# Issuing the fp32 projections of an attention step in four column tiles

## The edit

The k, q1, q and output projections issue, for each half of 512 tokens, four matmuls whose stationary operand is 32 columns of the weight and whose output is 32 partitions. The v projection does it for each of its eight blocks of 128 tokens, with 32 tokens as stationary operand and the 128 columns of the weight moving. Operands, results, waits and increments stay as they were.

```diff
             def project(g, pair, use, w, src):
                 region = claim(pe, g, pair, use)
                 for half in range(2):
-                    last = pe.matmul(region[:, half, :], w, src[:, 512 * half:512 * half + 512], start=True, stop=True)
+                    for c in range(4):
+                        last = pe.matmul(region[32 * c:32 * c + 32, half, :], w[:, 32 * c:32 * c + 32],
+                                         src[:, 512 * half:512 * half + 512], start=True, stop=True)
                 last.then_inc(s["ring_full"], 1)
...
                     for k in range(NB):
-                        last = pe.matmul(region[:, k // 4, 128 * (k % 4):128 * (k % 4) + 128],
-                                         xv[:, 128 * k:128 * k + 128], w_v[:, :], start=True, stop=True)
+                        for c in range(4):
+                            last = pe.matmul(region[32 * c:32 * c + 32, k // 4, 128 * (k % 4):128 * (k % 4) + 128],
+                                             xv[:, 128 * k + 32 * c:128 * k + 32 * c + 32], w_v[:, :], start=True, stop=True)
                     last.then_inc(s["ring_full"], 1)
...
                     for half in range(2):
-                        last = pe.matmul(region[:, half, :], w_o[:, 0:D], ctx_t[:, (g - 1) % 2, 0, 512 * half:512 * half + 512], start=True, stop=True)
+                        for c in range(4):
+                            last = pe.matmul(region[32 * c:32 * c + 32, half, :], w_o[:, 32 * c:32 * c + 32],
+                                             ctx_t[:, (g - 1) % 2, 0, 512 * half:512 * half + 512], start=True, stop=True)
                     last.then_inc(s["ring_full"], 1)
```

## The computation

```python
x = x + attn(layernorm(x))                      # 16 heads of 8
x = x + cell(layernorm(x))                      # six nodes, 8 heads of 16
# one node of the cell, 128 x 128 weights, fp32
q = ew[c, 0] * (nodes[in_q] @ We[eq] + be[eq])
k = ew[c, 1] * (nodes[in_k] @ We[ek] + be[ek])
v = ew[c, 2] * (nodes[in_v] @ We[ev] + be[ev])
nodes[c] = act_w[c] * mha(q, k, v, Wq[c], Wk[c], Wv[c], Wo[c]) + q
# mha: softmax(qh kh^T / sqrt(dh)) vh per head, then @ wo
```

## Where the time went without the edit

| what | before |
|---|---|
| time, median of 3 | 3351.62 us (3350.63 to 3353.87) |
| the profiled execution, and its span | 3350.09 us, 3348.3 us |
| busy: TensorE, VectorE, ScalarE | 94%, 82%, 67% of the span |
| chain that ended last, by engine | PE 85%, DVE 7%, issue 4%, ACT 2% |
| chain, lines of the projections | L690 6%, L708 2%, L724 2% |
| VectorE's row maximum (L1144) | 2048 of 1219 ns |
| weight load, mean of one | L769 (128x32 f32) 110 ns |

### One profiled run, no edit

How to read it: one execution, slowest core, us unless ns; L and a number is a source line. 1 busy time by engine, 2 the same in 40 slices (tenths; PEclk the granted TensorE clock), 3 DMA queues, 4 the chain that set the end, 5 groups by cost and what they waited for, 6 DMA issues and landing times.

```text
span 3348.3 us, 109004 instructions
## 1 busy us (share of the span) xinstructions
PE 3151.8 (94%) x42733; PEld 1251.1 (37%) x42733; DVE 2745.8 (82%) x2714; ACT 2247.9 (67%) x4321; POOL 761.3 (23%) x618
## 2 busy tenths in 40 slices
PE   4799999999999999999999999999999999999984
PEld 3133434334343333434333343434434333433321
DVE  7888878878888788888888888888888888888842
ACT  0067767766677676767777677777767777777674
POOL 1212212222022222112222221222222122222111
PEclk7699999999999999999999999999999999999997
DMA  8533344253443443445434344443433444444201
GB/s 191 126 75 71 84 93 107 61 115 83 89 104 91 100 92 82 101 87 109 104 94 84 93 86 93 103 108 90 105 81 90 96 87 109 100 98 79 56 30 34
DMA packets 172426, 308.08 MB, mean 92 GB/s; under 512 B 36762, under 2 KB 67118, under 8 KB 171694
## 3 DMA queue, kind: packets, MB, share of 16 engines
q1 hardware_dynamic: 171886, 300.59, 40.9%
HBM read 203.99 MB, written 96.49 MB: 90 GB/s over the span
## 4 chain that ended last, share of the span: by engine, by line
PE 85%; DVE 7%; issue 4%; ACT 2%; DMA 1%; SPq 0%; DVEq 0%; ACTq 0%
PE sc L745 25%; PE ring L756 25%; PE acc L769 24%; PE ring L690 6%; DVE mx L1144 5%; PE ring L708 2%; PE ring L724 2%; ACT probs L845 1%; DMA xt<-rest_t 1%; DVE xhat L1108 0%; PE ring L734 0%; DMA res_sb<-resid 0%; DVE stats L1089 0%; ACT L852 0%; ACT L845 0%
## 5 line engine op out<-in xcount | busy, mean ns | idle before, releaser
L845 ACT ACTIVATE probs<-sc 128x512 f32<-128x512 f32 x4096 | 2154.1, 602 | 873.1 <-PE sc L745 864.5
L1144 DVE TENSOR_REDUCE mx<-ring 128x1 f32<-128x1024 f32 x2048 | 2426.1, 1219 | 357.6 <-PE ring L756 357.1
L745 PE MATMUL sc<-q_aug,k_aug 99*32 99x512 bf16 x16384 | 1277.5, 384 | 61.3 <-issue 38.5
L756 PE MATMUL ring<-k_aug,q_aug 96*32 96x512 bf16 x16384 | 1277.6, 388 | 47.9 <-DVE mx L1144 38.7
L769 PE MATMUL acc<-probs,v_sb 128*32 128x512 f32 x8192 | 1067.4, 596 | 0.7 <-ACT ctx_t L864 0.7
L745 PEld LDWEIGHTS sc<-q_aug,k_aug 99*32 99x32 bf16 x16384 | 416.6, 95 | 1155.1 <-ACT probs L845 888.6
L756 PEld LDWEIGHTS ring<-k_aug,q_aug 96*32 96x32 bf16 x16384 | 424.8, 97 | 451.5 <-DVE mx L1144 117.5
L363 POOL CAST msp<-mx 128x32 bf16<-128x32 f32 x64 | 13.3, 209 | 1398.2 <-DVE mx L1144 1398.2
L769 PEld LDWEIGHTS acc<-probs,v_sb 128*32 128x32 f32 x8192 | 248.4, 110 | 213.5 <-ACT ctx_t L864 9.7
L905 POOL TENSOR_TENSOR ctx_t<-ctx_t,rden_b 128x2048 f32<-128x2048 f32 x32 | 146.4, 4574 | 729.6 <-DMA rden_b<-rdens 729.6
L984 DVE TENSOR_SCALAR q<-ring,w_a 128x1024 f32<-128x1024 f32 x62 | 79.6, 1284 | 45.7 <-PE ring L690 45.7
(11 more groups left out here) (118 smaller groups left out, 951.9 us busy)
## 6 DMA issues: line engine op xcount, KB each, us to landing
k_aug<-parts_k SPq DMA_DIRECT2D x384, 128.0 KB, 6.2
q_aug<-parts_q SPq DMA_DIRECT2D x384, 128.0 KB, 6.7
parts_k<-ksp SPq DMA_DIRECT2D x32, 768.0 KB, 4.2
parts_q<-qsp SPq DMA_DIRECT2D x32, 768.0 KB, 3.6
resid<-q SPq DMA_DIRECT2D x32, 512.0 KB, 2.8
xv<-xt SPq DMA_DIRECT2D x32, 512.0 KB, 4.9
res_sb<-resid SPq DMA_DIRECT2D x32, 512.0 KB, 5.9
rden_b<-rdens SPq DMA_DIRECT2D x256, 64.0 KB, 2.3
```

The lines of the kernel that those rows point to most:

```text
L745: last = pe.matmul(sc[32 * c:32 * c + 32, i % 3, :], k_aug[0:KM, g % 2, h, 128 * kc + 32 * c:128 * kc + 32 * c + 32], q_aug[0:KM, g % 2, h ...
L756: last = pe.matmul(region[32 * c:32 * c + 32, half, :], q_aug[0:KR, par, h, 128 * qb + 32 * c:128 * qb + 32 * c + 32], k_aug[0:KR, par, h, ...
L845: act.activation(probs[:, n % PRING, j, :], sc[:, i % 3, :], ACT.Exp).then_inc(s["exp_done"], 1)
L1144: dve.tensor_reduce(mx[:, u // 32, u % 32 // 4, u % 4:u % 4 + 1], region, AX.XY, ALU.max).then_inc(free, 1)
```

## Timing with the edit

Change in run time: +0.85%.

The changed kernel takes 3378.47 us (median of 5 runs, 3377.82 to 3391.71) against 3351.62 us before (median of 5, 3348.72 to 3357.25). The ratio is 1.0085, 95% interval 1.0067 to 1.0104: slower by 0.85%, or 28 us.

What follows compares the result with a forecast made beforehand. TensorE's stream was taken to bound the steps: 36 us from four projections a step plus 7 us from v, 43 us, less 2 us for ring waits, gave 3351.6 - 41 = 3310 us, 8 times in 10 between 3299 and 3334.

Steps and rivals of the forecast that it cites:

- a gain of 41 us: Whole kernel: 36 us from k, q1, q and output projections plus 7 us from v, together 43, less 2 for ring waits.
- what a projection holds TensorE for counts nearly in full: All steps: TensorE's stream bounds them, VectorE mostly waits, so shorter projections shorten the kernel; 43 us before ring waits.
- the time of a projection beyond its streaming, 0.31 us: k projection: 2.03 us held against 1.72 streamed; about 30 steps times 4 times 0.30 us gives 36 us.
- The doubt: v projection: 64 short matmuls might no longer hide weight loads, 110 ns of load in series with 107 ns of streaming.
- the 1.75 to 2.1 that were given: v projection: expected us in column tiles against 2.09 before, 0.0 to 0.33 saved 31 times, say 7 us.
- The named way to a slower kernel: v projection: serial weight loads make it 3.5 us, 1.4 more per step, kernel 3361 us; slower by over 0.2%: 0.07.
- The waits for ring regions: VectorE loses waiting time that it has, so only 2 us was taken off the 43 us gain.

Runs made afterwards that it cites:

- run 480: Not a run's label: in the changed kernel's stalls TensorE had run 480 to 521 records from the start of the earlier packet to the stop; 3378.47 us.

## Afterwards

### Why the prediction was wrong

The prediction was 3310 us, in a range of 3299 to 3334; the kernel took 3378.47 against 3351.62.

**The main cause.** The prediction forecast a gain of 41 us from "what a projection holds TensorE for counts nearly in full". The failing step was to price a projection only by how long its matmuls hold TensorE, and to take for granted that the stream is there to be run: the 192 instructions that a step gains were put at nothing. TensorE's instructions are brought by DMA in packets of 16 KB, some 246 instructions each by the counts of the two pages. With 192 more in a step of about 2,830, TensorE now reaches the end of a block twice in every two steps while the packet with the next block is held up by twelve 128 KB loads of keys and queries. It stops for 0.8 to 2.2 us, in the middle of a projection or among matmuls that the change did not touch, and goes on 1.3 to 1.8 us after the late packet has landed, in all 18 stalls of nine loop passes. The two stalls cost 1.57 and 1.47 us a pair of steps, measured against the same stretches of the same kernel with those loads cut to a sixteenth, where neither stall is left: 30 us over the ten pairs of the program's second loop (steps 9 to 28). When the projections were left at full width and as many instructions were added around them by cutting other matmuls in two, the stalls came in the same stretches, and the kernel took 3429.25 us against 3361.69 for the kernel before beside it. So it is the supply of instructions and not the tiled projection that stops TensorE. The page of the Trainium skill "Runtime: NRT & Kernel Launch", section "Instruction fetch mechanics", says that instructions come in blocks of 16 KiB, 256 instructions, and that crossing a boundary is "mostly hidden". The stalls lie 7 x 256 records of TensorE apart, which agrees with the block; hidden they are not when loads fill the DMA engines.

The stalls are not the whole miss. Without them a pair of steps would have taken 192.95 us against 193.56 before, 6 us less over the ten pairs: of the 2.1 to 2.2 us that the projections of a pair gained, 1.07 us went behind the loop's branch and 0.41 us into a wait for GpSimd, both told below.

**The gain was there, its size a little high.** The prediction took the time of a projection beyond its streaming, 0.31 us, for the emptying of the array and exposed weight loads when TensorE goes to full width and back, and expected all of it to go. Where no stall or wait is, a k, q1, q or output projection gained 0.18 to 0.26 us. "TensorEngine Tiling (Array Packing)" of the Trainium skill, section "Key Properties", says that changing the tiling mode drains TensorE; the trace agrees, with 2.03 us at full width and 1.77 us in tiles for the same streaming. How much of the difference is the drain and how much weight loads, no run shows.

**The v projection was right.** The doubt was whether the 64 matmuls of 128 columns that the v projection becomes, 27 ns apart, would hide their weight loads. They did: v gained 0.24 to 0.30 us, and holds TensorE for 1.86 us, inside the 1.75 to 2.1 that were given. The named way to a slower kernel, weight loads in series for 3.5 us, did not happen; the kernel was slower by a way that the prediction did not name.

**Two smaller terms were left out.** In the first step of a pair the output projection now waits for GpSimd, whose product, the input of the projection, was done in time before. In the kernel before, GpSimd's last operation there ended at 1523.64 us and the projection started at 1524.86. After, TensorE's timeline has:

```profile
1538.29 0.61 PE L761 MATMUL ring<-k_aug,q_aug 96*32 96x512 bf16 x8
1539.44 1.92 PE L728 MATMUL ring<-ctx_t,w_o 128*32 128x512 f32 x16 [0.54 <-POOL ctx_t L915]
```

GpSimd ends at 1537.42 + 1.89 = 1539.31 us, and TensorE, four shorter projections earlier, is there first. That slot, one of the 32 of a step, takes 5.03 us instead of 4.62, where those of the other projections ahead of it fell by 0.24 to 0.26. The waits for ring regions, for which 2 us had been taken off, did not grow: 34.9 us for row maxima against 38.7.

The two slots just behind the loop's branch take 10.13 us instead of 9.06. This stays open in part. The wait behind the branch is 2.8 to 3.2 us in five passes and 3.9 to 4.3 in four, while before it was 2.9 to 3.2 in all nine. In three passes there is a further stall 169 records behind the branch, which is 13 x 256 before the stall inside the q1 projection, at record 3497. The time of the two slots changes with every shift of the program (14.26 us with 128 more instructions in every other step) and stays high with the loads cut (10.88 us). Why the longer wait comes in some passes was not found.

Over the whole profiled execution the kernel lost 0.5 us ahead of step 0, 8.6 us in steps 1 to 8 and 23.4 us in steps 9 to 28, and gained 1.0 us in step 0 and 3.1 us behind step 28, where no loop is.

### What to carry to other kernels

Count the instructions that a change adds to an engine's stream, and look in the DMA view for the instruction queue: where its packets stop during a burst of loads, an engine can run out of instructions, wherever it happens to be. Here TensorE stood still where it had run 480 to 521 instructions since one packet started and could not yet use the next; in the kernel before the next had landed within 460. A wait of the engine itself named "issue", in the middle of a group that has no wait in the program, at the same place in every pass of a loop, is the sign; the share of "issue" in the chain that ended last is not, as most of its growth here, 223 of 248 us, lay ahead of GpSimd's product. Before a saving on the busiest engine is summed up, the engines that were done just in time (here GpSimd, 1.2 us ahead) have to be looked at too.

### What the runs showed of the hardware that was not expected

- The stalls lie whole multiples of 256 instructions apart, counted by place in the program: 1,792 records between the two of the changed kernel. 64 instructions more ahead of a loop moved the gap inside it by exactly 64 records, from 3497 to 3433.
- After a stall the four column tiles run apart: one started its last matmul 0.39 us behind the first score group of the next stage, and groups of eight were seen again only some 4 us later. In the slots of the q1 stall, 0.80 us of the 1.30 us lost is in the slot behind the projection.
- Matmuls of 128 columns in four tiles, 64 of them with as many weight loads in 1.86 us, ran nearly at the rate of the 512-column ones, which held TensorE for 1.77 us.
